# Attention values computed with queries on the rows, in banks of seven blocks

## The chip, the cores and the metric

The kernel runs on one core of a Trainium2 chip. The metric is the device time of one launch in microseconds. Besides TensorE (PE), which multiplies, the core has VectorE (DVE), ScalarE (ACT) and GpSimd (POOL); SyncE (SP) only starts transfers. Each engine works through its own list of instructions in order, and waits on semaphores that the others raise.

## What is computed

Eight sequences x of 256 positions by 128 features pass through three layers, all in fp32:

```python
x = x + 0.5 * ffn(layernorm(x))      # the "IN" layer
x = x + attention(layernorm(x))
x = x + 0.5 * ffn(layernorm(x))      # the "OUT" layer, same weights

# ffn: nine paths of width 32, one of them chosen per position
xm = mix[0]*x[t-1] + mix[1]*x[t] + mix[2]*x[t+1]
scores = tanh(xm @ Wo1 + bo1) @ Wo2 + bo2            # 9 per position
h = (xm @ W1[p] + b1[p]) for the p with the highest score
out = layernorm(x + h @ W2[p] + b2[p]) * gamma + beta

# attention: 16 heads, q and k of 16 features, v of 64, causal
kernel(q, k) = 1 + s + s*s/2, with s = q.k/4
y[i] = sum over j<=i of kernel(q_i, k_j) * v_j / (sum of the same kernel + 1e-12)
out = y @ Wo.T
```

The reference builds the kernel from a feature map and a scan over two chunks of 128 positions; the sum is the same as over all earlier positions.

## The kernel before, in words

All inputs lie in SBUF from the start. A sequence is two tiles of 128 positions. Weights of the attention are computed as 2*kernel = (s + 1)^2 + 1, so that numerator and denominator are both doubled. Heads come in four groups g of four.

`scores(n, g)` (L329, its matmul is L339) multiplies keys by queries, four heads at a time on four strips of 32 rows of the array, into the PSUM tensor S of four banks. `square` (L742) on ACT turns S into the tile A[m % 3], with three blocks of 128 by 128 per head: block 0 is the second key tile with the second query tile, block 1 the first with the first, block 2 the first key tile with the second query tile (off the diagonal). In A the keys are on the partitions and the queries along the row. `mask_scores` (L973) on DVE adds one to blocks 0 and 1 and multiplies by the causal mask; `one_more` (L751) on ACT adds one to block 2.

`values(n, g)` (L343, matmul L356) then has V as the stationary operand, 32 columns of it at a time on one of four strips of 32 columns of the array, and streams A past it: the result has value features on the partitions and the 256 queries along the row. For a group that is 16 matmuls, of 256 and of 128 columns. ACT copies it into `num` (`take_num`, L691). The denominators take a path of their own: `sum_keys` (L625) on POOL adds blocks 2 and 0, `sums` (matmul L370) multiplies by a pattern of ones into a bank Dn of its own, ACT copies (`take_den`, L765), DVE takes the reciprocal (`invert_den`, L979), POOL cuts it into bf16 parts (`cut_inverse`, L632 and L634), `spread_den` (matmul L380) spreads it over the partitions and `divide` (L985) multiplies `num` by it into yT, which is the stationary operand of `project_out` (L392).

Everything of TensorE but the scores, the sums and the bias goes through three PSUM banks G0 to G2, filled in turn. `fill` makes PE wait until the bank's last user has emptied it; `take` makes the user wait until it is filled. An fp32 matmul is recorded as two loads and two matmuls; a transpose as one of each.

The order on each engine is written out by hand: `front`, then `step(k)` for k from 0 to 7, then `tail`. In a step stand the tasks of several sequences: `only(sums, k - 2, 3)` is done if k - 2 is a sequence. In step k PE works on the IN layer of sequences k + 2 to k + 4, on the attention of k - 2 to k, and on the OUT layer of k - 4 and k - 3. ACT, DVE and POOL have orders of their own to match. At the end of POOL's `front` stand `sum_rows` and `inverse_rows` (L594 to L607 and three selects of L544), which write the patterns for `sums` and `spread_den`.

Of the kernel before, what the change touches and what calls it, by code (L numbers as in the profile page):

```python
# [17 lines left out]
HALF = HD // 2  # L18
# [5 lines left out]
NRING = 3  # L24
# [21 lines left out]
def macaron(nc, x_d, first_d, second_d, qk_d, v_d, o_d, out_d):  # L46
    with ExitStack() as ctx:
# [11 lines left out]
        head_row = sb("head_row", [P, NG, HALF])  # L59
        pick_row = sb("pick_row", [P, NG, P], BF16)  # L60
        minus_after = sb("minus_after", [P, 2])
        minus_half = sb("minus_half", [P, NT])
        eps = sb("eps", [P, 1])
# [6 lines left out]
        woT = sb("woT", [P, NG * 2, D])  # L70
# [13 lines left out]
        moments = per_layer("moments", 3, [P, NT, 2])  # L84
        rstd = per_layer("rstd", 3, [P, NT])
        shift = per_layer("shift", 3, [P, NT])
        xn = per_layer("xn", NX, [P, NT, D])
        xm = per_layer("xm", NX, [P, L])
        th = per_layer("th", 2, [NT * DM, P])
# [24 lines left out]
        num = [sb(f"num{i}", [P, NG, 2, L]) for i in range(2)]  # L114
        den = sb("den", [P, L])
        rden = sb("rden", [P, L])
        rden_high = sb("rden_high", [P, 2, L], BF16)
        rden_rest = sb("rden_rest", [P, L])
        rden_parts = sb("rden_parts", [P, L], BF16)
        yT = sb("yT", [P, NG, 2, L])  # L120

        S = ps("S", [P, GROUP, 512])
        Dn = ps("Dn", [P, 512])
# [11 lines left out]
        const_ready = sem("const_ready")  # L135
        rows_ready = sem("rows_ready")
        eps_ready = sem("eps_ready")
        cut_ready = sem("cut_ready")
        order_ready = sem("order_ready")
        bias_filled = sem("bias_filled")  # L140
        bias_ready = sem("bias_ready")
# [18 lines left out]
        sum_ready = sem("sum_ready")  # L160
        av_done = sem("av_done")
        den_ready = sem("den_ready")
        rden_ready = sem("rden_ready")
        rden_parts_ready = sem("rden_parts_ready")
# [45 lines left out]

        def source(f, n):
            return x_in[:, n, :, :] if f == IN else x_att[:, n, :, :]

        def await_source(eng, f, n):
            if f == OUT:
                await_drained(eng, "o", n)
            else:
                eng.wait_ge(x_loaded[0 if n == 0 else 1 if n < 3 else 2], 16)
# [26 lines left out]
        def _(pe):  # L245
# [19 lines left out]
            def gate_scores(n, f):  # L265
                await_drained(pe, "th", f, n)
                g_, done = fill(pe, "sc", f, n)
                rows = slice(0, DM * NT)
                pe.matmul(g_[:, 0:PATHS * NT], th[f][n % 2][:, :], wo2[rows, :], start=True, stop=True)\  # L269
                    .then_inc(done, 1)  # L270
# [15 lines left out]
            def path_out(n, f):  # L286
                if f == IN and n == 0:
                    pe.wait_ge(bias_ready, 1)
# [8 lines left out]
            def path_biases():  # L297
                pe.wait_ge(second_loaded, 16)
                for c in range(3):
                    mm = pe.matmul(Dn[0:PATHS, 0:D], b1[0:3 * DM, c, :], w2p[0:3 * DM, c, :], start=(c == 0),  # L300
                                   stop=(c == 2))
                mm.then_inc(bias_filled, 1)
# [40 lines left out]
            def values(n, g):  # L343
                m = NG * n + g
                for i in range(4):
                    if g == 0:
                        await_drained(pe, "v", n, i)
                pe.wait_ge(masked, m + 1)
                pe.wait_ge(off_ready, m + 1)
                g_, done = fill(pe, "n", n, g)  # L350
                a = A[m % NA]
                for e in range(2):
                    for key in range(NT):
                        for j in range(GROUP):
                            col = HD * (GROUP * g + j) + HALF * e
                            mm = pe.matmul(g_[HALF * j:HALF * (j + 1), L * e + P * key:L * (e + 1)],  # L356
                                           V[n % NX][:, key, col:col + HALF], a[:, 1:3, j, :] if key == 0 else a[:, 0, j, :],
                                           start=(key == 0), stop=(key == 1), skip_group_check=True)
                mm.then_inc(done, 1)

            def sums(n, g):
                m = NG * n + g
                if m == 0:
                    pe.wait_ge(rows_ready, 1)
                pe.wait_ge(sum_ready, m + 1)
                if g == 0 and n:
                    pe.wait_ge(den_ready, n)
                a = A[m % NA]
                for j in range(GROUP):
                    mm = pe.matmul(Dn[HALF * j:HALF * (j + 1), 0:L], head_row[:, g, :],  # L370
                                   a[:, 1:4:2, j, :], start=(g == 0), stop=(g == NG - 1), skip_group_check=True)
                mm.then_inc(av_done, 1)

            def spread_den(n, i):
                if n == 0:
                    pe.wait_ge(const_ready, 1)
                pe.wait_ge(rden_parts_ready, n + 1)
                g_, done = fill(pe, "b", n, i)
                for k in range(2):
                    mm = pe.matmul(g_[:, L * k:L * (k + 1)], pick_row[:, 2 * i + k, :], rden_parts[:, :], start=True,  # L380
                                   stop=True)
                mm.then_inc(done, 1)

            def project_out(n):
                if n == 0:
                    pe.wait_ge(o_loaded, 16)
                g_, done = fill(pe, "o", n)
                for i in range(NT):
                    for c in range(2 * NG):
                        if i == 0 and c % NG == 0:  # L390
                            await_drained(pe, "b", n, c // NG)
                        mm = pe.matmul(g_[:, D * i:D * (i + 1)], yT[:, c // 2, c % 2, P * i:P * (i + 1)],  # L392
                                       woT[:, c, :], start=(c == 0), stop=(c == 2 * NG - 1))
                mm.then_inc(done, 1)

            def front():
                transpose_in(0, IN)
                transpose_in(1, IN)
                path_biases()
                gate_hidden(0, IN)  # L400
                gate_scores(0, IN)
                path_hidden(0, IN, 0)
                gate_hidden(1, IN)
                path_hidden(0, IN, 1)
                transpose_hidden(0, IN, 0)
                transpose_hidden(0, IN, 1)
                gate_scores(1, IN)
                transpose_in(2, IN)
                path_out(0, IN)
                path_hidden(1, IN, 0)  # L410
                path_hidden(1, IN, 1)
                gate_hidden(2, IN)
                transpose_hidden(1, IN, 0)
                transpose_hidden(1, IN, 1)
                gate_scores(2, IN)
                path_hidden(2, IN, 0)
                path_out(1, IN)
                transpose_in(3, IN)
                path_hidden(2, IN, 1)

            def step(k):
                only(gate_scores, k - 4, OUT)
                only(transpose_seq, k)
                only(sums, k - 2, 3)
                only(transpose_hidden, k + 2, IN, 0)
                only(scores, k - 1, 1)
                only(gate_hidden, k + 3, IN)
                only(path_hidden, k - 4, OUT, 0)
                only(project_v, k - 1, 2)
                only(project, k, 0)  # L430
                only(path_hidden, k - 4, OUT, 1)
                only(project_v, k - 1, 3)
                only(transpose_hidden, k - 4, OUT, 0)
                only(values, k - 2, 3)
                only(transpose_hidden, k - 4, OUT, 1)
                only(scores, k - 1, 2)
                only(transpose_hidden, k + 2, IN, 1)
                only(sums, k - 1, 0)
                only(spread_den, k - 2, 0)
                only(project_v, k, 0)  # L440
                only(values, k - 1, 0)
                only(gate_scores, k + 3, IN)
                only(project, k, 1)
                only(path_out, k - 4, OUT)
                only(scores, k - 1, 3)
                only(path_out, k + 2, IN)
                only(path_hidden, k + 3, IN, 0)
                only(values, k - 1, 1)
                only(spread_den, k - 2, 1)
                only(transpose_in, k - 3, OUT)  # L450
                only(sums, k - 1, 1)
                only(transpose_in, k + 4, IN)
                only(scores, k, 0)
                only(project_out, k - 2)
                only(gate_hidden, k - 3, OUT)
                only(path_hidden, k + 3, IN, 1)
                only(sums, k - 1, 2)
                only(values, k - 1, 2)
                only(project_v, k, 1)
# [683 lines left out]
```

## Time and profile before

| | |
|---|---|
| median of 3 runs | 279.61 us (279.22 to 279.70) |
| the profiled execution's own time | 277.97 us |
| its span in the trace | 276.2 us |
| PE busy | 251.2 us, 91% |
| DVE busy | 177.2 us, 64% |
| ACT busy | 164.8 us, 60% |
| POOL busy | 133.2 us, 48% |
| mean granted clock of PE | 0.991 |
| chain of waits by engine | PE 75%, POOL 9%, DVE 9%, issue 3% |

A line of the profile names the line of the kernel, the engine, the operation, the tile written and the tiles read. For PE, a matmul that follows another closely overlaps it: its duration contains the way through the array, so the duration of one (some 275 ns for 128 columns) is not what one costs in a row. The page gives the idle time of an engine and what ended it. The chain of waits goes back from the last instruction, at each step to what released it.

### The profile page before, as it was taken

The page shows a single profiled execution, that of the slowest core. Times are in us where ns is not written, and L with a number is a line of the kernel's source. Part 1 is how long each engine was busy: PE and PEld are TensorE (multiplying, and loading weights), DVE is VectorE, ACT ScalarE, POOL GpSimd, SP SyncE. Part 2 cuts the span into 40 slices and gives each one's busy share as a digit, 9 for nine tenths or more (in the row PEclk, how much of TensorE's full clock was granted, in tenths as well). Part 3 has the DMA queues.
Part 4 walks back from the last instruction along what each step waited for, and adds up shares of the span by engine and source line. Part 5 has one row for each costly group of instructions (what it writes and reads, how often), then busy time and mean ns, then how long its engine had stood idle before and what let it go on. Part 6 is the DMA issues. An engine that isn't in the chain of part 4 may idle for free.

```text
span 276.2 us, 6944 instructions
## 1 busy us (share of the span) xinstructions
PE 251.2 (91%) x2710; PEld 171.6 (62%) x2710; DVE 177.2 (64%) x465; ACT 164.8 (60%) x314; POOL 133.2 (48%) x247
## 2 busy tenths in 40 slices
PE   0598879999999999999999999999999998999782
PEld 0266644756676577566766678667666854867671
DVE  2359656774767386567777559666664764787574
ACT  2333759777864985486628764878387647542310
POOL 4612677359245944173345455456374339451412
PEclk9999999999999999999999999999999999999978
DMA  7600000000000000000000000000000000000001
GB/s 240 216 0 1 4 1 0 2 2 2 0 4 2 0 2 2 0 2 1 2 21 1 4 2 19 2 2 0 21 2 1 2 21 0 4 2 0 21 19 38
DMA packets 5023, 4.63 MB, mean 17 GB/s; under 512 B 256, under 2 KB 4480, under 8 KB 4992
## 3 DMA queue, kind: packets, MB, share of 16 engines
q1 hardware_dynamic: 4416, 2.62, 3.2%
q10 hardware_dynamic: 576, 1.57, 1.5%
q8 instruction: 22, 0.36, 0.5%
q14 instruction: 9, 0.07, 0.1%
HBM read 3.14 MB, written 1.05 MB: 15 GB/s over the span
## 4 chain that ended last, share of the span: by engine, by line
PE 75%; POOL 9%; DVE 9%; issue 3%; ACT 2%; DMA 1%; POOLq 0%; DVEq 0%
PE G L356 15%; PE G L392 11%; PE G L326 9%; PE S L339 8%; PE G L293 6%; PE Dn L370 6%; PE G L275 5%; PE G L317 5%; PE G L282 4%; PE G L380 2%; POOL shift L568 2%; POOL rstd L563 2%; PE G L269 1%; PE G L252 1%; PE G L261 1%
## 5 line engine op out<-in xcount | busy, mean ns | idle before, releaser
L625 POOL TENSOR_TENSOR A<-A 128x512 f32<-128x512 f32 x32 | 41.1, 1287 | 72.2 <-ACT A L751 52.7
L742 ACT ACTIVATE A<-S 128x768 f32<-128x768 f32 x64 | 48.1, 806 | 5.3 <-PE S L339 5.3
L356 PE MATMUL G<-A,V 128*32 128x256 f32 (+1 forms) x1024 | 48.6, 328 | 0.1
L973 DVE SCALAR_TENSOR_TENSOR A<-A,causal 128x1024 f32<-128x1024 f32 x32 | 39.8, 1243 | 7.9 <-ACT A L742 7.6
L356 PEld LDWEIGHTS G<-A,V 128*32 128x32 f32 x1024 | 30.1, 110 | 22.4 <-issue 9.5
L985 DVE TENSOR_TENSOR yT<-num,G 128x1024 f32<-128x1024 f32 x16 | 19.5, 1220 | 29.1 <-PE G L380 29.1
L691 ACT ACTIVATE num<-G 128x512 f32<-128x512 f32 x32 | 19.1, 595 | 31.4 <-PE G L356 31.4
L326 PE MATMUL G<-wvT,xaT 128*128 128x512 f32 x64 | 34.0, 614 | 0.0
L392 PE MATMUL G<-woT,yT 128*128 128x128 f32 x256 | 30.6, 278 | 0.0
L339 PE MATMUL S<-qs,ks 32*128 32x128 f32 (+1 forms) x512 | 29.9, 347 | 0.6 <-ACT A L742 0.6
L392 PEld LDWEIGHTS G<-woT,yT 128*128 128x128 f32 x256 | 29.2, 192 | 0.8
L339 PEld LDWEIGHTS S<-qs,ks 32*128 32x128 f32 x512 | 23.1, 184 | 10.2 <-issue 5.7
L293 PE MATMUL G<-second,hT 99*128 99x128 f32 x192 | 26.2, 288 | 0.3 <-DVE hm L926 0.3
L293 PEld LDWEIGHTS G<-second,hT 99*128 99x128 f32 x192 | 24.4, 199 | 2.1 <-DVE hm L926 0.8
L691 ACT ACTIVATE hT<-G 99x384 f32<-99x384 f32 x32 | 15.4, 487 | 16.6 <-PE G L282 16.5
L275 PE MATMUL G<-first,xm 128*128 128x288 f32 x64 | 24.0, 459 | 0.7 <-DVE score L906 0.5
L691 ACT ACTIVATE V<-G 128x512 f32<-128x512 f32 x32 | 19.1, 597 | 6.4 <-PE G L326 6.3
L370 PE MATMUL Dn<-A,head_row 128*32 128x256 f32 x256 | 21.1, 389 | 0.6 <-POOL A L625 0.6
L926 DVE TENSOR_TENSOR hm<-G,hm 128x288 f32<-128x288 f32 x32 | 13.8, 438 | 9.6 <-PE G L275 9.3
L751 ACT ACTIVATE A<-A 128x512 f32<-128x512 f32 x32 | 20.0, 624 | 0.0
L727 ACT ACTIVATE th<-G,first 64x128 f32<-64x128 f32 x16 | 5.8, 362 | 22.8 <-PE G L261 22.8
L282 PE MATMUL G<-ident,hm 128*99 128x128 f32 x96 | 17.3, 293 | 0.9 <-DVE hm L926 0.9
(84 smaller groups left out, 375.6 us busy)
## 6 DMA issues: line engine op xcount, KB each, us to landing
out_dram<-x_out SPq DMA_DIRECT2D x8, 128.0 KB, 1.8
x_in<-in_x_dram SPq DMA_DIRECT2D x1, 640.0 KB, 9.3
second<-in_second_dram ACTq DMA_DIRECT2D x1, 589.5 KB, 4.7
woT<-in_wo_dram SPq DMA_DIRECT2D x1, 512.0 KB, 9.9
wvT<-in_wv_dram ACTq DMA_DIRECT2D x1, 512.0 KB, 8.6
x_in<-in_x_dram SPq DMA_DIRECT2D x1, 256.0 KB, 4.9
wqk<-in_wqk_dram ACTq DMA_DIRECT2D x1, 256.0 KB, 7.5
first<-in_first_dram ACTq DMA_DIRECT2D x1, 176.5 KB, 3.0
```

What stands on the lines that cost most here:

```text
L275: pe.matmul(g_[:, 0:HID], xm[f][n % NX][:, P * j:P * (j + 1)], w1, start=True, stop=True)\
L282: mm = pe.transpose(g_[0:KCH, P * c:P * (c + 1)], hm[f][n % 2][:, j, KCH * c:KCH * (c + 1)], ident[:, :])
L293: mm = pe.matmul(g_[:, D * j:D * (j + 1)], hT[f][n % 2][0:KCH, j, P * c:P * (c + 1)], w2[0:KCH, c, :], start=(c == 0), stop=(c == 2))
L326: pe.matmul(g_[:, :], xaT[n % 2][:, P * (i // 2):P * (i // 2 + 1)], wvT[:, 512 * (i % 2):512 * (i % 2) + 512], start=True, stop=True).then ...
L339: mm = pe.matmul(S[:, r, P * (1 - key):P * (3 - 2 * key)], k_[rows, P * key:P * (key + 1)], q_[rows, P * key:L], start=True, stop=True)
L356: mm = pe.matmul(g_[HALF * j:HALF * (j + 1), L * e + P * key:L * (e + 1)], V[n % NX][:, key, col:col + HALF], a[:, 1:3, j, :] if key == 0 ...
L370: mm = pe.matmul(Dn[HALF * j:HALF * (j + 1), 0:L], head_row[:, g, :], a[:, 1:4:2, j, :], start=(g == 0), stop=(g == NG - 1), skip_group_ch ...
L392: mm = pe.matmul(g_[:, D * i:D * (i + 1)], yT[:, c // 2, c % 2, P * i:P * (i + 1)], woT[:, c, :], start=(c == 0), stop=(c == 2 * NG - 1))
L625: pool.tensor_tensor(a[:, 3, :, :], a[:, 2, :, :], a[:, 0, :, :], ALU.add).then_inc(sum_ready, 1)
L691: return act.activation(out, src, ACT.Copy)
L742: act.activation(a[:, 0:3, pair_, :].rearrange("p b h q -> p h b q"), S[:, pair_, 0:3 * P].rearrange("p h (b q) -> p h b q", q=P), ACT.Squ ...
L973: dve.scalar_tensor_tensor(v, v, 1.0, wide, ALU.add, ALU.mult).then_inc(masked, 1)
```

## The change

The off-diagonal plus one moves from ACT to POOL. The values are computed with A as the stationary operand, 128 columns of it, and V as the moving one, with a column of ones behind each head's 64 values: the result has queries on the partitions, and per head 64 numerators and the denominator. The 32 blocks of a sequence (16 heads by two query tiles) are put seven to a bank into five banks (7, 7, 7, 7, 4). DVE divides out of the bank into y, PE transposes y four pieces to a bank (four banks per sequence), ACT copies that into yT, and `project_out` goes in two halves. The denominators' own path, with its matmuls, its copies and its constants, is gone. Dn's bank joins the ring, which has four. Scores whose matmul had 64 rows of `th` now take 128, the rest zero. DVE writes the zeros and the ones once at its start. The orders of all four engines are new, and in the diff the first `front` is PE's and the second POOL's; the attention of a sequence comes a step later and its OUT layer two.

```diff
-NRING = 3
+NRING = 4
...
-        V = [sb(f"V{i}", [P, NT, HEADS * HD]) for i in range(NX)]
-        A = [sb(f"A{i}", [P, 4, GROUP, P]) for i in range(NA)]
+        V = [sb(f"V{i}", [P, NT, HEADS, HD + 1]) for i in range(NX)]
+        A = [sb(f"A{i}", [P, 3, GROUP, P]) for i in range(NA)]
...
+            def values(n, i):
+                if i == 0:
+                    for j in range(4):
+                        await_drained(pe, "v", n, j)
...
+                blocks = range(FIT * i, min(FIT * (i + 1), BLOCKS))
+                m = NG * n + blocks[-1] // (NT * GROUP)
+                pe.wait_ge(masked, m + 1)
+                pe.wait_ge(off_ready, m + 1)
+                g_, done = fill(pe, "n", n, i)
+                for b in blocks:
+                    g, t, j = b // (NT * GROUP), b // GROUP % NT, b % GROUP
+                    a, v = A[(NG * n + g) % NA], V[n % NX]
+                    to = g_[:, (HD + 1) * (b % FIT):(HD + 1) * (b % FIT + 1)]
+                    mm = pe.matmul(to, a[:, 1 + t, j, :], v[:, 0, GROUP * g + j, :], start=True, stop=(t == 0))
+                    if t:
+                        mm = pe.matmul(to, a[:, 0, j, :], v[:, 1, GROUP * g + j, :], start=False, stop=True)
                 mm.then_inc(done, 1)
...
+            def transpose_out(n, i):
+                t, g0 = i // 2, i % 2 * 2
+                await_drained(pe, "n", n, fit_of(g0 + 1) if t else (NT * GROUP * (g0 + 1) + GROUP - 1) // FIT)
+                g_, done = fill(pe, "y", n, i)
+                for c in range(4):
+                    b = NT * GROUP * (g0 + c // 2) + GROUP * t + 2 * (c % 2)
+                    mm = pe.transpose(g_[:, P * c:P * (c + 1)], y[n % 2][:, b:b + 2, :].rearrange("p b f -> p (b f)"),
+                                      ident[:, :])
...
             def front():
+                path_biases()
                 transpose_in(0, IN)
                 transpose_in(1, IN)
-                path_biases()
...
             def front():
-                input_scaling(0, IN)
                 halves()
                 residual(0, IN)
+                input_scaling(0, IN)
+                residual(1, IN)
...
-                sum_rows()
-                inverse_rows()
...
-            def sum_keys(n, g):
+            def one_more(n, g):
                 m = NG * n + g
                 a = A[m % NA]
-                pool.tensor_tensor(a[:, 3, :, :], a[:, 2, :, :], a[:, 0, :, :], ALU.add).then_inc(sum_ready, 1)
+                pool.wait_ge(squared, 2 * m + 2)
+                pool.tensor_scalar(a[:, 2, :, :], a[:, 2, :, :], 1.0, 1.0, ALU.add, ALU.mult).then_inc(off_ready, 1)
...
+            def take_out(n, i):
+                g_, done = take(act, "y", n, i)
+                if n:
+                    await_filled(act, "o", n - 1, i // 2)
+                copy(yT[:, i // 2, i % 2 * 2:i % 2 * 2 + 2, :, :], g_[:, :].rearrange("p (g c q) -> p g c q", g=2, c=2))\
+                    .then_inc(done, 1)
...
             def divide(n, i):
+                g_, done = take(dve, "n", n, i)
+                if n >= 2:
+                    await_filled(dve, "y", n - 2, 3)
+                k = min(FIT, BLOCKS - FIT * i)
+                blocks = g_[:, 0:k * (HD + 1)].rearrange("p (b f) -> p b f", f=HD + 1)
+                den_ = den[(NFIT * n + i) % 2][:, 0:k]
+                link.then(dve.tensor_scalar(den_, blocks[:, :, HD], 2 * EPS_DEN, 1.0, ALU.add, ALU.mult))
+                link.then(dve.reciprocal(den_, den_))
+                dve.tensor_tensor(y[n % 2][:, FIT * i:FIT * i + k, :], blocks[:, :, 0:HD],
+                                  den_.unsqueeze(2).to_broadcast([P, k, HD]), ALU.mult).then_inc(done, 1)
...
-            def add_attention(n):
+            def add_attention(n, i):
+                g_, done = take(dve, "o", n, i)
+                dve.tensor_tensor(x_att[:, n, i, :], g_[:, 0:D], x_mid[:, n, i, :], ALU.add).then_inc(done, 1)
```

PE's new step, by its sequences: the IN layer of k + 2 to k + 4; `project` and `project_v` of k - 1 (the last `project_v` in the next step); `scores` of k - 1 (group 0) and k - 2; `values` of k - 2 (banks 0 to 2) and k - 3 (banks 3 and 4); `transpose_out` of k - 3 and k - 2, `project_out` of k - 3; the OUT layer of k - 4 to k - 6.

## Rows read from the trace of the kernel before

**Rows 1.** The page: busy time and share of the span of each engine.

```profile
PE 251.2 (91%) x2710; PEld 171.6 (62%) x2710; DVE 177.2 (64%) x465; ACT 164.8 (60%) x314; POOL 133.2 (48%) x247
```

**Rows 2.** Busy time of each engine by stage: stretch, length, busy (count) each, granted clock, DMA.

```profile
0.00:7.50 7.50, 0.00 (x0) 0.02 (x1) 1.99 (x12) 2.36 (x4) 3.75 (x26) 1.00 0.75 247
7.50:48.00 40.50, 32.52 (x202) 21.26 (x202) 25.04 (x94) 22.43 (x48) 21.64 (x57) 1.00 0.09 33
48.00:120.00 72.00, 72.00 (x839) 46.95 (x838) 47.13 (x112) 51.16 (x99) 35.48 (x57) 1.00 0.01 2
...
250.00:276.00 26.00, 18.00 (x128) 14.39 (x119) 15.97 (x57) 5.28 (x12) 5.67 (x12) 0.91 0.07 21
```

**Rows 3.** The chain of waits in order, 60 to 90 us: start, length, what.

```profile
63.49 1.05 PE G L326 x2
...
65.41 0.86 PE G L326 x2
66.27 1.44 PE G L356 x32
...
69.07 0.57 PE Dn L370 x8
...
77.97 0.32 PE G L380 x2
...
80.10 3.77 PE G L392 x32
```

**Rows 4.** Groups by line, PE, shapes apart: out<-in, shapes, count | busy, mean.

```profile
L392 PE MATMUL G<-woT,yT 128*128 128x128 f32 x256 | 30.6, 278 | 0.0
L282 PE MATMUL G<-ident,hm 128*99 128x128 f32 x96 | 17.3, 293 | 0.9 <-DVE hm L926 0.9
```

**Rows 5.** PE in order of time, 60 to 84 us: start, length from first start.

```profile
69.57 0.39 PE L380 MATMUL G<-rden_parts,pick_row 128*128 128x256 bf16 x2
69.80 1.02 PE L326 MATMUL G<-wvT,xaT 128*128 128x512 f32 x2
...
72.19 0.39 PE L269 MATMUL G<-first,th 64*128 64x18 f32 x2
```

**Rows 6.** Line L269, all its matmuls: shortest/median/longest in ns.

```profile
L269 PE MATMUL G<-first,th x32: 253/272/394, 13.5 to 263.9; 64*128 64x18 f32 x32
```

**Rows 7.** Weight loads, columns as in rows 4.

```profile
L392 PEld LDWEIGHTS G<-woT,yT 128*128 128x128 f32 x256 | 29.2, 192 | 0.8
```

**Rows 8.** POOL in order of time, 31 to 38 us.

```profile
31.78 0.20 POOL L594 MEMSET head_row<- 128x128 f32 x1
...
36.77 0.19 POOL L562 TENSOR_SCALAR a_rstd<-a_moments 128x2 f32<-128x2 f32 x1
```

**Rows 9.** PE in order of time, a wait in the front and one near the end.

```profile
39.47 0.44 PE L308 MATMUL G<-ident,xa 128*128 128x128 f32 x2 [1.39 <-ACT xa L703]
...
233.77 0.39 PE L380 MATMUL G<-rden_parts,pick_row 128*128 128x256 bf16 x2 [1.01 <-POOL rden_parts L634]
```

**Rows 10.** Groups by line, the other engines.

```profile
L751 ACT ACTIVATE A<-A 128x512 f32<-128x512 f32 x32 | 20.0, 624 | 0.0
L691 ACT ACTIVATE num<-G 128x512 f32<-128x512 f32 x32 | 19.1, 595 | 31.4 <-PE G L356 31.4
L985 DVE TENSOR_TENSOR yT<-num,G 128x1024 f32<-128x1024 f32 x16 | 19.5, 1220 | 29.1 <-PE G L380 29.1
L979 DVE RECIPROCAL rden<-den 128x256 f32<-128x256 f32 x8 | 13.9, 1732 | 1.6 <-ACT den L765 1.6
L926 DVE TENSOR_TENSOR hm<-G,hm 128x288 f32<-128x288 f32 x32 | 13.8, 438 | 9.6 <-PE G L275 9.3
L911 DVE TENSOR_TENSOR hit<-score,best 128x18 f32<-128x18 f32 x16 | 2.9, 179 | 0.5
L625 POOL TENSOR_TENSOR A<-A 128x512 f32<-128x512 f32 x32 | 41.1, 1287 | 72.2 <-ACT A L751 52.7 <-DVE A L973 19.6
L632 POOL TENSOR_SCALAR rden_high<-rden,minus_after 128x256 bf16<-128x256 f32 x8 | 3.8, 477 | 1.6 <-DVE rden L979 1.3
```

More of the change, by code:

```diff
@@ L215, in await_source @@
             if f == OUT:
-                await_drained(eng, "o", n)
+                for i in range(NT):
+                    await_drained(eng, "o", n, i)
             else:
@@ L267, in gate_scores @@
                 g_, done = fill(pe, "sc", f, n)
-                rows = slice(0, DM * NT)
-                pe.matmul(g_[:, 0:PATHS * NT], th[f][n % 2][:, :], wo2[rows, :], start=True, stop=True)\
-                    .then_inc(done, 1)
+                if f == IN and n == 0:
+                    pe.wait_ge(padding_ready, 1)
+                pe.matmul(g_[:, 0:PATHS * NT], th[f][n % 2][:, :], wo2, start=True, stop=True).then_inc(done, 1)
             def path_hidden(n, f, j):
@@ L341, in scores @@
                 mm.then_inc(s_filled, 1)
[L343 to L347, printed above, removed]
+            def values(n, i):
+                if i == 0:
+                    for j in range(4):
+                        await_drained(pe, "v", n, j)
+                if n == 0 and i == 0:
+                    pe.wait_ge(ones_ready, 1)
+                blocks = range(FIT * i, min(FIT * (i + 1), BLOCKS))
+                m = NG * n + blocks[-1] // (NT * GROUP)
@@ L348, in values @@
                 pe.wait_ge(masked, m + 1)
                 pe.wait_ge(off_ready, m + 1)
[L350 to L358, printed above, removed]
@@ L359, in values @@
-                mm.then_inc(done, 1)
[L361 to L372, printed above, removed]
@@ L382, in spread_den, with project_out @@
                 mm.then_inc(done, 1)
-            def project_out(n):
-                if n == 0:
+            def project_out(n, i):
+                if n == 0 and i == 0:
                     pe.wait_ge(o_loaded, 16)
[L387 to L393, printed above, removed]
+                for q in range(2):
+                    await_drained(pe, "y", n, 2 * i + q)
+                g_, done = fill(pe, "o", n, i)
+                for c in range(2 * NG):
+                    mm = pe.matmul(g_[:, 0:D], yT[:, i, c // 2, c % 2, :], woT[:, c // 2, c % 2, :], start=(c == 0),
+                                   stop=(c == 2 * NG - 1))
@@ L423, in step @@
-                only(transpose_seq, k)
[L424 to L458, printed above, removed]
```

605 lines of the change are left out of this document (322 added, 283 removed).

## The prediction

> **What bounds the kernel now.** I read the page's first two parts, then busy time by stage, then the chain of waits in order of time, and last PE's matmuls and weight loads by line. PE is busy for 251.2 of 276.2 us [rows 1], and its granted clock is at the upper of its two levels (2.4 GHz) but for the end, where it is 0.91 on the mean [rows 2]. By stage the picture is sharper: from 48 to 120 us PE has no idle time at all, and nearly all of the 25 us of idle lies at the ends: 7.5 before the first matmul, 8.0 in the rest of the front (40.50 less 32.52) and 8.0 from 250 on [rows 2]. In the same stretch DVE is busy 47 of 72, ACT 51, POOL 35. The chain of waits in the middle is PE piece after piece, with no other engine in between [rows 3]. So the middle costs what PE's stream costs, and any time added to that stream is added to the kernel; what ACT, DVE or POOL save there is worth nothing. The question is how long the new stream of PE is.
>
> **What PE no longer does.** In the chain one group of values is 1.44 us, one of sums 0.57, one pair of the spread 0.32 [rows 3]. The spread in PE's own order takes 0.23 from its first start to the next group's (69.57 to 69.80) [rows 5]; the rest of the 0.32 is what a change between narrow strips of the array and the whole of it costs. The same can be seen on L326: 1.05 after a group on strips, 0.86 after one on the whole array [rows 3]; L326's own work is the same. Both views taken together I put one such change at 0.10 each way, and a group in its piece of the chain holds one of the two. There are 32 groups of values, 32 of sums, 16 of the spread: 32 x (1.44 + 0.10) + 32 x (0.57 + 0.10) + 16 x 0.22 = 49.3 + 21.4 + 3.5 = 74.2 us. About one in three of these groups has another group on strips beside it, with no change to save: 24 x 0.12 = 2.9 off. Removed: 71.3 us. (Without any credit for the changes it would be 46.1 + 18.2 + 3.5 = 67.8; that is the low end.)
>
> **What PE does instead.** For each sequence 16 heads need one block for the first query tile and two for the second: 48 matmuls, 384 in all. All operands are fp32, so each is two loads and two matmuls, 768 pairs; L392 has the same form, 8 x 16 matmuls and x256 in its rows [rows 4, 7]. Each pair now loads 128 columns of A, where the old one loaded 32 columns of V, and streams 65 columns. What does such a pair cost? The trace has two near neighbours. L392 loads 128 columns and streams 128: (3.77 - 0.19)/32 = 0.112 us a pair, with 0.19 for the change in front of it as on L326 [rows 3]. There load and stream could each be the limit. L269 tells them apart: it loads 128 columns and streams only 18. Two of them take 0.39 from the first start to the last end, one takes 0.27 at the median [rows 5, 6], so the second ends 0.12 after the first. A stream seven times shorter has saved nothing: the load sets the pace. L392's loads are in flight 29.2 of the 30.6 us that its matmuls take, a second sign of it [rows 4, 7]. The bounds of a pair are 0.107 and 0.120; below, unless the load is not the limit (a rival below), nothing speaks for less than the time of the L392 pair. I take 0.112: 768 x 0.112 = 86.0 us.
>
> On this the Trainium skill, "TensorE: Matmul & The Clock Gate", section "LDWEIGHTS (loading the stationary operand)", says that a load takes its number of columns over 1.2 GHz, whatever the rows: 107 ns here, which would make the term 82. The trace agrees, as L269 with 64 rows is no quicker than L392 with 128.
>
> The transposes of y: 8 x 4 x 4 = 128, one pair each, of 128 by 128. L282's have 99 columns and run in threes; the group of 96 is busy 17.3 us, 0.18 each with the way through the array of every group [rows 4]. In a row of whole-array groups that way is hidden, and the pace is that of L392's pair: 0.110, between 0.107 and 0.18. 128 x 0.110 = 14.1 us. `project_out` in two halves is the same 256 pairs. The score matmul with 128 rows in place of 64 costs nothing more, since columns and not rows set it, and it saves a change of strips, at most 16 x 0.1; left out. Added: 86.0 + 14.1 = 100.1. **PE's stream grows by 100.1 - 71.3 = 28.8 us** (25 to 37 by the bounds above).
>
> **The other engines.** ACT loses L751 (20.0), num (19.1) and den, and gains 32 copies of the size of num's, 19.1 [rows 10]: some 141 us. DVE loses L985 and L979, 33.4 us. A divide is an addition of 7 numbers, a reciprocal of 7 and a product of 448. L911 with 18 columns is 0.18, the product lies between L926 (288 columns, 0.44) and L985 (1024, 1.22): 0.61; the reciprocal lies between 0.18 and L979's 1.73 for 256 numbers, and nearest to the small one [rows 10]. With the two waits of a chain about 1.1 us for a bank, 40 banks 43 us, so DVE has 177 - 33 + 43 + a little = 188 us, 62% of 304. POOL trades L625's 1.29 for an instruction with one input of 512, between L632's 0.48 for 256 and L625's 1.29: 0.85, 32 times, and loses `cut_inverse`; it falls to about 100 us. None of them reaches PE. The plus one on POOL is 0.2 us later than on ACT at 0.62, but DVE's mask of the same tile takes longer, so the values wait for that. All of it lies beside PE's stream and costs nothing in the middle; if that cover were gone, the divides are the largest, 43 us.
>
> **The ends.** In the front POOL writes the patterns for `sums` and `spread_den` from 31.78 on, and `seq_scaling(1)` stands behind them at 36.77 [rows 8]; PE then waits 1.39 for what hangs on it [rows 9]. With these gone I count 2.0 off (0 to 5.0). The zeros and ones that DVE writes fall in the 4 us in which it waits for x. POOL also does `halves` and two residuals ahead of the first two scalings, which brings the first transposes later; the biases, which stood behind them on PE, move in front of them, where PE is idle anyway. I take the two as even (each 1 to 3 us). The wait of 1.01 for rden_parts at 233.77 goes [rows 9]: 1.0. The fourth bank of the ring and the new orders can only win what is idle or late; in the middle there is next to nothing, so I take 1.3, between 0 and 8, the idle of one end [rows 2]. The deeper staging leaves more PE work for the tail, but the last sequence's chain, about 20 us after its `project_out`, is the same.
>
> **The sum.** 28.8 - 2.0 - 1.0 - 1.3 = +24.5 us. The profiled execution took 277.97, 1.77 more than its span, and lies 1.64 under the median of the runs. 277.97 + 24.5 = 302.5 on that execution's scale, 304.1 on the median's: I predict 304 us.
>
> **Rivals.** (1) The idle at the ends shrinks: the 8.0 of the tail is PE waiting for one sequence's chain, and a longer stream fills such holes. If half of both ends goes and the changes of strips are dearer than taken, 8 + 3 off: 293 (288 to 296). For it speaks that the tail gets more PE work; against it that the front has less to fill with, since the attention comes a step later. (2) The results' path holds PE back: a bank of values is held through three DVE instructions in DVE's order, then transposes wait for y and `project_out` for ACT. If a bank's wait of 0.4 us comes in 30 of the 40, +12: 316 (312 to 325). Against it, PE's step is 32 us for DVE's 23. (3) The other side, faster: the load is not the limit, and a pair costs what its 65 columns stream, 65/128 x 0.112 = 0.057. Then values are 43.8 and the kernel is at 304 - 42 = 262. It decides from 0.112 - 24.5/768 = 0.080 us a pair downward. L356's pairs on strips, 1.44 us for 32, stand for such a pace, but they are narrow loads; L269 stands against it. The same would come if the second load of a pair were left out; the counts of loads and matmuls in the rows are equal, so it is not. (4) Pairs at 81 ns: values 62.2, 23.8 less, 280: no change. In the trace no whole-array pair is under L392's 0.112.
>
> That figure stands in the same page of the Trainium skill, section "Back-to-back issue gap", for a stream of load and matmul pairs of 128 columns; by it L392's 256 pairs would take 21 us, and the trace has 30.6, so it disagrees.
>
> **How the numbers follow.** The forecast (296 to 312) 0.62, rival 1 0.16, rival 2 0.15, rival 3 0.04, rival 4 0.03. The range 288 to 315 takes in rival 1 and the nearer half of rival 2 and leaves out some 0.13. A measurement tells this kernel from an unchanged one at about 0.2%. Faster: rival 3 and a remnant of 4, 0.05; within 0.2%: 0.02; slower: 0.93.
>
> **What would show it.** In the new trace the values' matmuls come x768 and every second one starts 0.11 after the last; if they stand 0.06 apart, rival 3 holds. PE is busy over 91% of the longer span, with the values' line first in the chain at some 28% of it. The transposes of y are x128, about 14 us. DVE has about 188 us, ACT 141, POOL about 100, and PE waits for none of them in the middle; idle in the middle stages with DVE or ACT as its end would be rival 2. The wait after POOL's patterns is gone. The prediction is wrong if the load can run ahead of more than one matmul, or if the granted clock falls to its lower level in waits that the old stream did not have.

## The result and the profile after

The changed kernel takes 298.28 us (median of 4 runs, 297.90 to 298.56), the kernel before 279.65 us beside it: ratio 1.067 (95% interval 1.065 to 1.069), 18.6 us slower. The forecast was 304 us with a range of 288 to 315. The profiled execution after took 298.06 us with a span of 296.3 us, against 277.97 and 276.2: the spans differ by 20.1 us. Runs over 1.5% above the fastest of the same kernel, two of b_borders and one of the kernel before beside it, are left out of all times below.

The page of the kernel after, first and fourth part: busy time, then the chain of waits by engine and by line.

```profile
PE 276.5 (93%) x2294; PEld 233.5 (79%) x2294; DVE 177.0 (60%) x576; ACT 144.7 (49%) x274; POOL 94.3 (32%) x196
...
PE 87%; DVE 5%; POOL 3%; DMA 1%; ACT 1%; issue 1%; ACTq 0%; DVEq 0%; POOLq 0%
PE G L352 19%; PE G L320 10%; PE G L374 10%; PE G L354 10%; PE S L333 9%; PE G L286 5%; PE G L268 5%; PE G L311 5%; PE G L363 5%; PE G L275 3%; PE G L254 2%; DMA second<-in_second_dram 1%; PE G L245 1%; PE G L263 1%; POOL rstd L579 1%
```

L352 and L354 are the two matmuls of the new values, L363 the transposes of y, L374 is `project_out` (L392 before), L320 the projection of V (L326 before), L263 the scores of the paths (L269 before). PE is busy 25.3 us longer than in [rows 1], and idle for 19.8 us in place of 25.0. DVE, ACT and POOL are busy no longer than before.

Busy time by stage, kernel after (columns as in [rows 2]).

```profile
7.50:48.00 40.50, 33.66 (x189) 23.40 (x193) 27.70 (x114) 21.05 (x48) 16.34 (x42) 0.96 0.10 33
48.00:120.00 72.00, 72.00 (x629) 61.39 (x622) 43.17 (x128) 39.91 (x73) 24.91 (x44) 1.00 0.01 1
120.00:190.00 70.00, 70.00 (x618) 60.21 (x617) 38.67 (x112) 37.01 (x69) 22.19 (x39) 1.00 0.01 2
...
276.00:296.30 20.30, 13.38 (x98) 11.10 (x98) 15.52 (x62) 4.33 (x10) 7.08 (x15) 0.97 0.11 33
```

The middle is still PE without a gap. The weight loads (second pair of numbers) are in flight 61 of 72 us where they were 47 [rows 2]: the stream is now one of loads.

The chain of waits in order, kernel after.

```profile
101.98 0.22 PE G L352 x2
102.20 0.22 PE G L354 x2
...
103.32 0.44 PE G L363 x4
103.76 0.13 PE G L263 x2
103.89 0.96 PE G L311 x4
...
110.20 1.12 PE G L352 x10
...
119.08 1.78 PE G L374 x16
```

A pair is one load and one matmul; an fp32 matmul is two pairs, a transpose one. A pair takes 0.112 us with 65 columns streamed (1.12 for the ten at 110.20), 0.111 with 128 (L374), 0.110 in the transposes (L363).

The divide and the plus one, kernel after: the product and the reciprocal on DVE, the plus one on POOL.

```profile
L978 DVE TENSOR_TENSOR y<-G,den 128x448 f32<-128x448 f32 x32 | 20.0, 624 | 1.1
L977 DVE RECIPROCAL den<-den 128x7 f32<-128x7 f32 x32 | 6.4, 201 | 1.1
L620 POOL TENSOR_SCALAR A<-A 128x512 f32<-128x512 f32 x32 | 29.1, 911 | 96.6 <-ACT A L727 96.4
```

### The profile page after: what moved, and what is told of

Its sections match the earlier page's. It is cut to its first block, busy times and chain, and to the rows that moved or that the text cites. A ratio compares the mean times of both kernels' runs of the same rounds, so it can differ in the third digit from the quotient of the medians.

```text
span 296.3 us, 6148 instructions
## 1 busy us (share of the span) xinstructions
PE 276.5 (93%) x2294; PEld 233.5 (79%) x2294; DVE 177.0 (60%) x576; ACT 144.7 (49%) x274; POOL 94.3 (32%) x196
## 3 DMA queue, kind: packets, MB, share of 16 engines
HBM read 3.14 MB, written 1.05 MB: 14 GB/s over the span
## 4 chain that ended last, share of the span: by engine, by line
PE 87%; DVE 5%; POOL 3%; DMA 1%; ACT 1%; issue 1%; ACTq 0%; DVEq 0%; POOLq 0%
PE G L352 19%; PE G L320 10%; PE G L374 10%; PE G L354 10%; PE S L333 9%; PE G L286 5%; PE G L268 5%; PE G L311 5%; PE G L363 5%; PE G L275 3%; PE G L254 2%; DMA second<-in_second_dram 1%; PE G L245 1%; PE G L263 1%; POOL rstd L579 1%
## 5 line engine op out<-in xcount | busy, mean ns | idle before, releaser
L352 PE MATMUL G<-V,A 128*128 128x65 f32 x512 | 78.3, 273 | 0.0
L352 PEld LDWEIGHTS G<-V,A 128*128 128x128 f32 x512 | 69.2, 192 | 4.2 <-issue 2.9
L620 POOL TENSOR_SCALAR A<-A 128x512 f32<-128x512 f32 x32 | 29.1, 911 | 96.6 <-ACT A L727 96.4
L354 PE MATMUL G<-V,A 128*128 128x65 f32 x256 | 49.5, 275 | 0.0
L354 PEld LDWEIGHTS G<-V,A 128*128 128x128 f32 x256 | 38.9, 192 | 0.0
L320 PE MATMUL G<-wvT,xaT 128*128 128x512 f32 x64 | 34.4, 620 | 0.0
L976 DVE TENSOR_SCALAR den<-G 128x7 f32<-128x7 f32 (+1 forms) x40 | 6.5, 163 | 43.3 <-PE G L354 29.7
L374 PEld LDWEIGHTS G<-woT,yT 128*128 128x128 f32 x256 | 30.2, 192 | 1.8 <-issue 1.3
L374 PE MATMUL G<-woT,yT 128*128 128x128 f32 x256 | 31.3, 276 | 0.0
L677 ACT ACTIVATE yT<-G 128x512 f32<-128x512 f32 x32 | 19.0, 594 | 19.8 <-PE G L363 19.8
L677 ACT ACTIVATE hT<-G 99x384 f32<-99x384 f32 x32 | 15.5, 490 | 20.1 <-PE G L275 19.4
L286 PEld LDWEIGHTS G<-second,hT 99*128 99x128 f32 x192 | 23.5, 193 | 2.2 <-issue 1.4
L286 PE MATMUL G<-second,hT 99*128 99x128 f32 x192 | 24.5, 276 | 0.3 <-ACT hT L677 0.3
L978 DVE TENSOR_TENSOR y<-G,den 128x448 f32<-128x448 f32 (+1 forms) x40 | 23.4, 584 | 1.4
L578 POOL TENSOR_SCALAR rstd<-moments 128x2 f32<-128x2 f32 x16 | 7.5, 468 | 51.1 <-DVE moments L878 50.3
```

What stands on the lines that cost most here:

```text
L286: mm = pe.matmul(g_[:, D * j:D * (j + 1)], hT[f][n % 2][0:KCH, j, P * c:P * (c + 1)], w2[0:KCH, c, :], start=(c == 0), stop=(c == 2))
L320: pe.matmul(g_[:, :], xaT[n % 2][:, P * (i // 2):P * (i // 2 + 1)], wvT[:, 512 * (i % 2):512 * (i % 2) + 512], start=True, stop=True).then ...
L352: mm = pe.matmul(to, a[:, 1 + t, j, :], v[:, 0, GROUP * g + j, :], start=True, stop=(t == 0))
L354: mm = pe.matmul(to, a[:, 0, j, :], v[:, 1, GROUP * g + j, :], start=False, stop=True)
L374: mm = pe.matmul(g_[:, 0:D], yT[:, i, c // 2, c % 2, :], woT[:, c // 2, c % 2, :], start=(c == 0), stop=(c == 2 * NG - 1))
L620: pool.tensor_scalar(a[:, 2, :, :], a[:, 2, :, :], 1.0, 1.0, ALU.add, ALU.mult).then_inc(off_ready, 1)
```

## Experiments

Kernels named a_ are variants of the kernel after, those named b_ of the kernel before. A run of the kernel before stood beside each batch; its medians on the chips used lay at 278.1 to 279.4 us, and single runs of it between 277.6 and 280.9, so differences under 1 us are not read as shown. "By the ratios" compares two kernels through the kernel before that ran beside each; it is used where they ran on different chips.

### The stream widened to 128 and to 195 columns

```diff
-                    to = g_[:, (HD + 1) * (b % FIT):(HD + 1) * (b % FIT + 1)]
-                    mm = pe.matmul(to, a[:, 1 + t, j, :], v[:, 0, GROUP * g + j, :], start=True, stop=(t == 0))
+                    h, at = GROUP * g + j, (HD + 1) * (b % FIT)
+                    k = min(128, 512 - at, (HD + 1) * (HEADS - h))
+                    to = g_[:, at:at + k]
+                    mm = pe.matmul(to, a[:, 1 + t, j, :], v[:, 0, :, :].rearrange("p h f -> p (h f)")[:, (HD + 1) * h:(HD + 1) * h + k],
+                                   start=True, stop=(t == 0), skip_group_check=True)
...
```

The second matmul (t = 1) is changed in the same way, and the second kernel has 195 in place of 128.

> The kernel after, but each matmul of the values streams up to 128 columns of V (the next head's too) where it streamed 65; the surplus lands on the next block of the bank and is overwritten by it. Theory 1, the load of 128 columns sets the pace of a pair (0.112 us, as L374's pairs with 128 columns): no change, 298.3 +-1. Rival, the stream sets it and a pair of 65 columns is bound by something else in the way: pairs grow by the 63 columns, about 0.05 us each, 768 x 0.05 = +40, 338.

> The same with up to 195 columns (three heads). Theory 1: the stream overtakes the load at about 128 columns; a pair of 195 columns takes 195/1.2 GHz = 0.163 us by the pace of L311's 256 columns (0.216 us). With the shorter ones at the ends of banks and heads that is 108.9 us for the values in place of 86.0: +22.9, 321. Rival, the load and the stream add up: 0.112 + 0.054 more for each pair of both widened kernels, so this one lies some 40 above the one with 128 columns.

Measured: 297.8 us with 128 columns (ratio to the kernel before 1.069, 1.064 to 1.074; the kernel after unchanged had 1.067 and 1.065), and 328.8 us with 195 (1.179, 1.173 to 1.185), 31.0 above the kernel with 128 columns beside it. The sum in the second expectation was mis-worked: its rule, the longer of 0.112 us and the pace of L311 (0.216 us for 256 columns), summed over the lengths that the code gives, is 115.7 us for the values and not 108.9, so +29.7. The measured difference is within 1.3 us of that.

The chain of waits in order, first a_wide128, then a_wide195.

```profile
108.88 0.22 PE G L354 x2
109.10 0.22 PE G L357 x2
109.32 1.12 PE G L354 x10
```

```profile
118.74 0.33 PE G L354 x2
119.07 0.33 PE G L357 x2
119.40 1.64 PE G L354 x10
```

Twice the columns take the same 0.112 us a pair, three times take 0.164. Something other than the stream sets the pace up to some 130 columns streamed (an estimate, 0.112 us by L311's pace), and the stream beyond that; the two do not add up. The third rival of the prediction is out, and so is the reading that a pair is slowed by something that grows with the columns.

That this something is the load rests on the loads' own durations. On the kernel before, the shortest is 106 ns with 32 columns (L356), 162 with 99 (L282) and 182 to 186 with 128 (L269, L392): some 0.8 ns a column, which for 128 makes 0.10 to 0.11 us (an estimate). No run loads few columns and streams few on the whole array, so a floor of 0.11 us a pair whatever the load is not ruled out by a run.

### The transposes of y twice

```diff
-                for c in range(4):
+                for c in (0, 1, 2, 3, 0, 1, 2, 3):
```

> The kernel after with each transpose of y done twice into the same place: 128 more pairs on PE, nothing more on any other engine. Theory, PE's stream is the time: 128 x 0.110 = +14.1 over the kernel after. Rival, PE has slack that the idle row does not show (overlaps that are only modelled): +10 or less.

Measured: 310.9 us against 297.6 for the kernel after in the same batch (a_again), +13.3; the spans of the profiled executions, 309.9 and 295.8, differ by 14.1. What is put on PE's stream is paid in full or nearly so.

> The kernel after, unchanged, as the measure for the variants of it on the same chip: ratio to the kernel before 1.067 as in its first measurement, +-0.003.

Measured: 297.6 us, ratio 1.065 (1.061 to 1.068).

### The divide's product twice

```diff
                 link.then(dve.reciprocal(den_, den_))
+                link.then(dve.tensor_tensor(y[n % 2][:, FIT * i:FIT * i + k, :], blocks[:, :, 0:HD],
+                                            den_.unsqueeze(2).to_broadcast([P, k, HD]), ALU.mult))
                 dve.tensor_tensor(y[n % 2][:, FIT * i:FIT * i + k, :], blocks[:, :, 0:HD],
                                   den_.unsqueeze(2).to_broadcast([P, k, HD]), ALU.mult).then_inc(done, 1)
```

> The kernel after with the product of each divide done twice on DVE: 40 x 0.68 = 27 us more busy time on DVE, and each bank of the values held 0.68 us longer. Theory, DVE and the results' path lie beside PE's stream: +0 to 2, which come from the tail, where the last sequence's divides are on the path. Rival (the second of the prediction), the path of the results sets PE's pace at some banks: 0.68 at 10 to 40 banks, +7 to +27.

Measured: 298.95 us against 297.61, +1.3, with overlapping intervals (1.065 to 1.073 against 1.061 to 1.068). The stages of a_divide_twice, columns as in [rows 2]:

```profile
48.00:120.00 72.00, 72.00 (x628) 60.84 (x621) 52.10 (x141) 39.55 (x73) 24.52 (x44) 1.00 0.01 1
120.00:190.00 70.00, 70.00 (x618) 60.19 (x617) 44.73 (x121) 36.93 (x69) 21.96 (x38) 1.00 0.01 1
```

DVE has 9 and 6 us more than the kernel after in these stages and PE has no idle time. The second rival (the results' path holds PE back) is out with four banks.

### The ring of three

```diff
-NRING = 4
+NRING = 3
```

> The kernel after with a ring of three banks, as before the change, same orders. If PE's stream alone sets the time in the middle and the fourth bank only hides what is hidden anyway: +0 to 3. If the results' path (a bank held through three instructions of DVE) needs the fourth bank: PE waits 0.3 us or more at most of the 270 fills, +15 to +60. I lean to the second, +20: with three banks PE is two fills ahead, 1.9 us on the mean, and a divide takes 1.1 us and stands in DVE's queue.

Measured: 313.85 us (ratio 1.127, 1.121 to 1.133), +16 against the kernel after. The stages of a_ring3 and one of its waits, PE in order of time:

```profile
48.00:120.00 72.00, 68.76 (x588) 57.66 (x587) 40.24 (x117) 38.00 (x70) 24.20 (x43) 1.00 0.01 1
120.00:190.00 70.00, 69.64 (x607) 59.29 (x610) 38.65 (x115) 35.83 (x67) 20.09 (x35) 1.00 0.01 1
190.00:250.00 60.00, 56.61 (x463) 47.87 (x456) 28.66 (x82) 26.48 (x48) 13.01 (x23) 0.94 0.02 6
```

```profile
107.35 1.10 PE L311 MATMUL G<-xaT,wqk 128*128 128x256 f32 x4 [0.44 <-DVE y L978]
```

With three banks PE waits for the users of the banks, which is the kind of wait that the second rival described; DVE's divide is only a part of it. Of PE's waits the trace puts 1.7 us down to the divide and 5.6 to ACT's copies out of the banks. PE is idle 8.8 us more than in the kernel after and busy 6.5 more, part of that at a lower clock (0.94 from 190 to 250 us); how the 16 us divide among these was not taken apart. The prediction put ring and orders together at 1.3 us won; that is too small for what the ring does to this kernel. (The orders were made for four banks, so this is not the time of a kernel planned for three.)

### The border between strips and the whole array

```diff
-                pe.matmul(g_[:, 0:PATHS * NT], th[f][n % 2][:, :], wo2, start=True, stop=True).then_inc(done, 1)
+                pe.matmul(g_[:, 0:PATHS * NT], th[f][n % 2][0:DM * NT, :], wo2[0:DM * NT, :], start=True, stop=True).then_inc(done, 1)
```

> The kernel after, but the score matmul loads the 64 rows of th that hold data, as before the change, so that it runs on a strip of the array. Theory 2, a border between a strip and the whole array costs 0.09 to 0.10 us in PE's stream: 16 groups, two borders each at most (a few lie beside other strips): +2.4 to +3.0, 301. Rival, the padding is worth nothing and the line's saving comes from its waits: +0 to 0.5.

And the other way round, in the kernel before:

```diff
-        th = per_layer("th", 2, [NT * DM, P])
+        th = per_layer("th", 2, [P, P])
...
-                pe.matmul(g_[:, 0:PATHS * NT], th[f][n % 2][:, :], wo2[rows, :], start=True, stop=True)\
-                    .then_inc(done, 1)
...
+                pe.matmul(g_[:, 0:PATHS * NT], th[f][n % 2][:, :], wo2, start=True, stop=True).then_inc(done, 1)
...
+            for layer in th:
+                for tile in layer:
+                    ins = dve.memset(tile[NT * DM:, :], 0.0)
...
```

> The kernel before with th padded to 128 rows of zeros, as the change does it, and nothing else of the change. Theory 2, each border between a strip and the whole array costs 0.09 to 0.10 us: of the 16 score groups with two borders each a few lie beside strips anyway, so 22 borders or so go: -2.2 (-1.6 to -3.0). Rival, the saving is the order's and not the padding's: -0 to -0.3.

Measured: a_th64 300.5 us, 2.9 above a_again on another chip (ratios 1.078 and 1.065, intervals apart) and 2.7 above a_wide128 beside it. b_th128 276.6 us, ratio 0.991 (0.988 to 0.995): 2.4 us faster than the kernel before by the ratio, 1.5 by the medians. Its runs differ in mean granted clock, and the only one at 0.993 is the quickest (274.85), so this size is known to some 1 us. The same place in a_th64's chain as was shown for the kernel after:

```profile
104.71 0.32 PE G L263 x2
105.03 1.06 PE G L311 x4
```

The pair of score matmuls takes 0.32 with 64 rows and 0.13 with 128, and the next group 1.06 in place of 0.96. One group on a strip between groups on the whole array therefore costs 0.29 us for its two borders, or 0.14 to 0.15 each. PE's list has 79 borders in the kernel after and 101 in a_th64: 22 x 0.14 = 3.1, measured 2.9. It has 180 in the kernel before and 162 in b_th128: 18 x 0.14 = 2.5, measured 1.5 to 2.4.

How the 0.29 falls on the two borders is not settled. Here the strip group's own piece grew by 0.19 and the next by 0.10. In the kernel before, L326 takes 0.19 more behind a strip group [rows 3], and a group of L356 1.44 behind a whole-array group [rows 3] but 1.30 behind a strip group:

```profile
84.36 0.57 PE Dn L370 x8
84.92 1.30 PE G L356 x32
```

### The front

```diff
                 input_scaling(3, IN)
+                sum_rows()
+                inverse_rows()
                 output_scaling(0, IN)
...
                 input_scaling(4, IN)
-                sum_rows()
-                inverse_rows()
```

> The kernel before with the patterns for the sums and the spread written by POOL right after the fourth input scaling, where it idles from 15.3 to 22.7 us, instead of at the end of its front. The prediction's term for this was 2.0 (0 to 5.0): -2.0. Rival, PE only waits for something else then, and the front's chain is as long: -0 to -0.5.

Measured: 275.0 us, ratio 0.989 (0.984 to 0.994), 3.1 us faster than the kernel before. PE no longer waits where it had waited 1.39 us in [rows 9]. But two of the six runs took 278.1 us, at a mean granted clock of 0.989, and four 274.9 to 275.1, at 0.995 or 0.996; the kernel before has 277.8 to 278.1 at 0.986 to 0.991 in its shortest ones. The profiled run is one of the two: PE is idle for 22.9 us in place of 25.0 and busy for 2.3 us more, its clock being 0.96 from 7.5 to 48 us. So the early patterns take 2.1 us of idle time away; what more there is in the 3.1 is not separated from the clock.

```diff
+                input_scaling(0, IN)
                 halves()
                 residual(0, IN)
-                input_scaling(0, IN)
```

> The kernel after with POOL's front in the old order: the first input scaling before the halves and the first residual. The first transposes then start some 2.6 us earlier. If the two moves were even, as I took it, the later start costs nothing because PE waits for the second sequence's norm and DVE's taps anyway: -0.5 to +0.5. Rival, the later first scaling is on the path of the whole front: -1.5 to -2.6.

Measured: 296.7 us against 297.6, -0.9, intervals 1.058 to 1.065 and 1.061 to 1.068. PE in order of time, a_scale_first, then the kernel after:

```profile
7.66 0.69 PE L245 MATMUL G<-ident,xn 128*128 128x128 f32 x2
11.32 0.69 PE L245 MATMUL G<-ident,xn 128*128 128x128 f32 x2 [2.97 <-ACT xn L689]
```

```profile
9.87 0.69 PE L245 MATMUL G<-ident,xn 128*128 128x128 f32 x2 [2.62 <-ACT xn L689]
12.23 0.69 PE L245 MATMUL G<-ident,xn 128*128 128x128 f32 x2 [1.67 <-ACT xn L689]
```

The first transposes come 2.2 us sooner and the second ones only 0.9, and the total moved by 0.9. That the two agree may be chance: in a_again, the kernel after once more, the same rows start at 10.69 and 13.04, 0.8 later than above. The difference lies between the two expectations and is not separated from zero by the timing.

### A version that beats both kernels, and one that does not

b_all is the kernel before with the padding of b_th128, the patterns of b_patterns and this:

```diff
             def front():
+                path_biases()
                 transpose_in(0, IN)
                 transpose_in(1, IN)
-                path_biases()
```

> The kernel before with the padded th, the patterns written early, and the biases ahead of the first transposes on PE: what the change does for PE besides the values. If the terms are independent: -2.2 - 2.0 and -0.3 to -1.2 for the biases: -5, so 1.8% faster than the kernel before.

Measured: 271.9 us, ratio 0.977 (0.972 to 0.982): 6.5 us faster than the kernel before and some 25 faster than the kernel after by the ratios.

b_borders is b_all with three places of PE's step reordered:

```diff
-                only(sums, k - 2, 3)
                 only(transpose_hidden, k + 2, IN, 0)
+                only(sums, k - 2, 3)
...
-                only(values, k - 2, 3)
                 only(transpose_hidden, k - 4, OUT, 1)
+                only(values, k - 2, 3)
...
-                only(sums, k - 1, 1)
                 only(transpose_in, k + 4, IN)
+                only(sums, k - 1, 1)
                 only(scores, k, 0)
+                only(gate_hidden, k - 3, OUT)
                 only(project_out, k - 2)
-                only(gate_hidden, k - 3, OUT)
```

> The kernel b_all (271.9 us, 0.977 of the kernel before) with three places of PE's step reordered so that groups on strips of the array stand side by side: sums(k-2,3) behind a transpose and next to scores(k-1,1), values(k-2,3) next to scores(k-1,2), sums(k-1,1) next to scores(k,0) and gate_hidden(k-3) next to those in front of project_out. Only the order changes, 16 times a strip group gets a strip neighbour. From a_th64 (22 borders more, +2.9 us) and b_th128 (18 fewer, -1.5 to -2.4) a border costs some 0.13 us, not the 0.10 of the prediction: 32 borders fewer, -4.2; if a change between strips of rows and strips of columns costs as much as one to the whole array, only the way in and out of the group between goes, 0.19 each: -3.0. Rival, the orders were balanced against waits, and later transposes or an earlier gate cost as much as the borders give: -0 to +2.

Measured: 282.5 us, ratio 1.011 (1.005 to 1.017), some 9.5 us slower than b_all by the ratios (the spans of the profiled executions differ by 8.7); even the rival had expected at most +2. Its borders fell from 163 to 139. Stages of b_borders, and two of its waits:

```profile
48.00:120.00 72.00, 69.94 (x816) 46.06 (x819) 47.99 (x110) 50.44 (x99) 36.92 (x60) 1.00 0.01 1
120.00:190.00 70.00, 66.12 (x762) 46.82 (x755) 44.17 (x105) 42.86 (x80) 32.46 (x49) 0.98 0.02 6
```

```profile
136.40 0.41 PE L262 MATMUL G<-xm,first 128*32 128x128 f32 x4 [1.71 <-DVE xm L905]
...
168.90 0.41 PE L262 MATMUL G<-xm,first 128*32 128x128 f32 x4 [1.71 <-DVE xm L905]
```

PE's busy time is 2.2 us less than b_all's (248.7 against 250.9), its idle time 11 us more (32.2 against 21.3), and part of it stands in the middle, where b_all had none. The gate (L262), moved in front of `project_out`, waits for DVE's taps: the 3.6 us of `project_out` had covered them. Its waits come to 9.6 us in six places, where b_all has one of 1.3, so this move makes most of the loss. The other two moves were not taken apart.

## Why the prediction was right, and where its sum was off

The sign, the mechanism and the range held. The sum was 24.5 us; the spans differ by 20.1 and the medians by 18.6. The measured 298.3 lies between the forecast of 304 and rival 1 (293), whose two parts, dearer borders and less idle time at the ends, both came in part.

- **The values, 86.0.** 29% of the chain is 86 us, each pair 0.112. a_wide128 and a_wide195 show that the stream is not what costs this, and the loads' durations speak for the load; the prediction had read both from one pair of rows with 18 columns [rows 5, 6].
- **The transposes, 14.1.** a_y_twice adds 14.1 to the span.
- **What PE no longer does, 71.3.** This is the term that was mis-sized. PE's busy time grew by 25.3 and not by 28.8, so 3.5 us more went away than was counted (a_again has 1.3 us less busy time than the kernel after, so the 3.5 is known to about that). The step that failed is "I put one such change at 0.10 each way": a_th64 has 0.29 for the two and not 0.20. Of the two views that it rested on, the spread had 0.09 and L326 0.19 (1.05 against 0.86 [rows 3]). There are 101 borders fewer (180 to 79), close to the 104 credited in the 128 less 24, but 22 of them belong to the padded scores. These were left out at "at most 16 x 0.1" and are worth 2.9 us by a_th64 and 1.5 to 2.4 by b_th128. With 0.14 a border the 101 give 14.1 in place of the 10 credited, 4.1 more, which is near the gap. This is an estimate: the borders of the removed groups were not measured one by one.
- **The ends, -4.3.** Idle time fell by 5.2: 2.6 up to 48 us and 2.6 from 190 us on. The patterns (2.0 forecast) take 2.1 us of idle time away in b_patterns and 3.1 from its median, both within the bounds given. Taking the later first scaling and the early biases as even was not refuted: the first costs 0.9 by a_scale_first, which is not clear of zero; the second was not measured alone.
- **The ring, within the 1.3.** What ring and orders won over the time before was not measured alone; some 2 of the 5.2 us are left for them after the patterns and the wait for rden_parts (1.0 [rows 9]). As a description the term was wrong: without the fourth bank this kernel loses 16 us (a_ring3).
- **The other engines.** DVE was put at 188 and has 177.0. Its product is 0.624 (0.61 forecast) and the reciprocal 0.20. All divides are busy 37.7 us and not 43, since the forecast counted their waits as busy, and the rest of its work took some 4.5 us less, most of it for what the last section tells. The plus one on POOL is 0.91 (0.85 forecast), and POOL has 94.3 us. None of it is on the path, as a_divide_twice shows for the largest.

The bounds "25 to 37" were added up wrongly: with every term at its worst (0.120 a pair, 0.18 a transpose, 67.8 removed) the upper one is 47. The forecast does not rest on it.

The remaining 1.5 us between the difference of the spans and that of the medians is the scatter of the kernel before, whose profiled execution (277.97) was quicker than all four runs behind its median.

The rival of 81 ns a pair is out as well. The Trainium skill gives that figure ("TensorE: Matmul & The Clock Gate", section "Back-to-back issue gap"), and no row of four or more whole-array fp32 pairs in the two chains has less than 0.106 us a pair. Its rule for the load (section "LDWEIGHTS (loading the stationary operand)"), columns over 1.2 GHz, gives 107 ns; the trace agrees, with 0.110 to 0.112 us for 128 columns.

## What to carry to other kernels

Before an operand is made the stationary one, count loads and not only products: here an fp32 matmul with 128 stationary columns costs 0.112 us for each of its two pairs with 65 columns streamed and with 128, so a stream of 65 pays for twice what it does. The old narrow matmuls on four strips took 1.44 us for 32 pairs [rows 3], 0.045 each. Look at what stands on PE's list between two narrow groups, and pad a small operand to the whole array where that is free; but move a group only together with the work that hides its input: in b_borders one group moved ahead of its cover waited 8.3 us more, and 24 borders fewer won 2.2 us of busy time.

## What was not expected of the hardware

A border between a group on strips and one on the whole array costs PE 0.14 to 0.15 us on the mean of the two, 0.29 for both (a_th64). Single borders were seen at 0.10 to 0.19.

The granted clock can fall in the front in one execution and not in another of the same kernel. Stages of the kernel after, then of its repeat a_again:

```profile
36.00:40.00 4.00, 4.00 (x10) 2.51 (x9) 2.17 (x11) 1.45 (x3) 0.81 (x3) 0.60 0.00 0
```

```profile
28.00:48.00 20.00, 18.24 (x132) 13.00 (x132) 15.91 (x62) 13.33 (x30) 8.57 (x22) 1.00 0.01 2
```

In the first the mean of 0.60 means that most of the 4 us ran at the lower level, 1.2 GHz; from 30 to 36 us PE had been busy for 4.23 of 6 us. In a_again it was busy for 4.24 of the same 6 us, and the clock stayed up. The spans are 296.3 and 295.8, so it costs little here, but it is of the size of the effects that the front's experiments were after.

In the kernel before, some of DVE's instructions took longest beside POOL's `sum_keys`, an addition of two inputs of 512 columns (L625). POOL, then DVE, in order of time, kernel before; the last line is the same instruction of a later sequence, with no L625 beside it:

```profile
73.59 1.27 POOL L625 TENSOR_TENSOR A<-A 128x512 f32<-128x512 f32 x1 [4.70 <-ACT A L751]
```

```profile
73.84 1.05 DVE L914 TENSOR_TENSOR hm<-hit,best 128x18 f32<-128x18 f32 x1
...
174.33 0.18 DVE L914 TENSOR_TENSOR hm<-hit,best 128x18 f32<-128x18 f32 x1
```

The product of 18 columns takes 0.18 us, but 1.05 in the three places between 60 and 250 us where it starts 0.25 us into an L625, and then the two end within 0.03 us of each other. DVE's first output step (L946, two inputs as well) has a median of 344 ns before and after, but the longest took 849 before and 360 after (L939), so that the mean went from 440 to 343. The kernel after has no such addition on POOL, and its L907, which is L914's twin, never takes over 181 ns. No run took only L625 away, so this is read from the coincidence in time.
